# Earlier layer-0 weights and first tables in the prologue of a four-layer graph kernel

### What is the reference?

```python
def _L0_gnn_ref(x, adj, W, b):
    h_N = jnp.matmul(adj, x)
    h_cat = jnp.concatenate([x, h_N], axis=-1)
    return jnp.maximum(jnp.einsum('nd,od->no', h_cat, W) + b, 0.0)
...
def _L1_gnn_ref(z, dist_matrix, W, B, mu, sigma):
    h = z @ W + B
    mask = (dist_matrix < CUTOFF) & ~jnp.eye(N, dtype=bool)
    r = jnp.where(mask, dist_matrix, 1.0)
    sens = jnp.exp(-(1.0 / r - 1.0 / mu[0]) ** 2 / (2.0 * sigma[0] ** 2))
    return jnp.where(mask, sens, 0.0) @ h
...
h = jnp.maximum(_layernorm(x, axis=-1), 0.0)
x = x + _L0_gnn_ref(h, adj, L0_gnn_W, L0_gnn_b)
h = jnp.maximum(_layernorm(x, axis=-1), 0.0)
x = x + _L1_gnn_ref(h, adj, L1_gnn_W, L1_gnn_B, L1_gnn_mu, L1_gnn_sigma)
...
```

### What does the change do?

An earlier wait for the first weights, a later one for the rest, two copies moved.

The loads of `W0n` and `W0x` join the first group of parameter loads (`par_f`, now five), in front of the others on ScalarE's queue. TensorE no longer waits for the other parameters before block 0 but before block 1. VectorE copies the tables 0 and 1 between the second and the third group of row statistics. VectorE and TensorE wait for five loads, where it was three, before the first attention weights.

```diff
--- before.py
+++ after.py
@@ -382,7 +382,7 @@
         @block.tensor
         def _(pe):
             pe.wait_ge(consts, 3)
-            pe.wait_ge(par_f, 3 * 16)
+            pe.wait_ge(par_f, 5 * 16)
             pe.wait_ge(wf_ok, 2)
             for e in range(2):
                 mm = nc.tensor.matmul(bank(6)[:, 2 * e * P:2 * (e + 1) * P], Wf[:, e * P:(e + 1) * P], wf_rep,
@@ -514,7 +514,6 @@
                     pe.wait_ge(x_new[1], i)
                 turn_result(1, i)
 
-            pe.wait_ge(par_in, 12 * 16)
             turn_first(0)
             turn_first(1)
             first_table(0)
@@ -527,6 +526,7 @@
                     first_table(c + AHEAD)
                 logit_terms(c)
 
+            pe.wait_ge(par_in, 10 * 16)
             for b in range(1, NB):
                 for c in range(NC):
                     if c == 0:
@@ -714,10 +714,10 @@
         @block.scalar
         def _(act):
             nc.scalar.preload_act_table_set("natural_log_exp_and_others")
-            for dst, src in ((Wf, wf), (wf2_c, wf2.unsqueeze(1)), (wf1_c, wf1.unsqueeze(1))):
+            for dst, src in ((Wf, wf), (wf2_c, wf2.unsqueeze(1)), (wf1_c, wf1.unsqueeze(1)),
+                             (W0n, w0T[P:2 * P, :]), (W0x, w0T[0:P, :])):
                 act.dma_start(dst, src).then_inc(par_f, 16)
-            for dst, src in ((W0x, w0T[0:P, :]), (W0n, w0T[P:2 * P, :]), (W1, w1),
-                             (b1_bc, b1.partition_broadcast(P)),
+            for dst, src in ((W1, w1), (b1_bc, b1.partition_broadcast(P)),
                              (b0_c, b0.unsqueeze(1)), (b31_c, b31.unsqueeze(1)),
                              (mu_c, mu.partition_broadcast(P)), (sg_c, sigma.partition_broadcast(P)),
                              (bf1_c, bf1.partition_broadcast(P)), (bf2_c, bf2.partition_broadcast(P)),
@@ -1019,15 +1019,21 @@
                 dve.wait_ge(s_stat, 7 * i + 6)
                 nc.vector.tensor_scalar(var0[:, g], var0[:, g], EPS, None, ALU.add).then_inc(s_stat, 1)
 
+            def first_table(b):
+                dve.wait_ge(s_gmm, b + 1)
+                nc.vector.tensor_copy(block_cols(Ga_flat, b), bank(4 + b % 2)).then_inc(s_g, 1)
+
             first_stats(0)
             dve.wait_ge(consts, 3)
-            dve.wait_ge(par_f, 3 * 16)
+            dve.wait_ge(par_f, 5 * 16)
             nc.vector.tensor_scalar(wf_rep[:, 0:P], ident[:, :], 0.0, wf2_c, ALU.mult, ALU.add).then_inc(wf_ok, 1)
             nc.vector.tensor_scalar(wf_rep[:, P:2 * P], ident[:, :], 0.0, wf1_c, ALU.mult, ALU.add).then_inc(wf_ok, 1)
             first_stats(1)
+            first_table(0)
+            first_table(1)
             first_stats(2)
             first_stats(3)
-            dve.wait_ge(par_in, 12 * 16)
+            dve.wait_ge(par_in, 10 * 16)
             nc.vector.reciprocal(imu_c, mu_c).then_inc(dconst, 1)
             nc.vector.tensor_tensor(sg2_c, sg_c, sg_c, ALU.mult).then_inc(dconst, 1)
             dve.wait_ge(dconst, 2)
@@ -1044,10 +1050,6 @@
             def logit_terms(b):
                 dve.wait_ge(f2_mm, b + 1)
                 nc.vector.tensor_scalar(block_cols(f2_bc, b), bank(6), bf2_c, None, ALU.add).then_inc(f2_ok, 1)
-
-            def first_table(b):
-                dve.wait_ge(s_gmm, b + 1)
-                nc.vector.tensor_copy(block_cols(Ga_flat, b), bank(4 + b % 2)).then_inc(s_g, 1)
 
             def row_stats(L, b):
                 hold(dve, (x_new[L], b + 1))
@@ -1128,8 +1130,6 @@
                 add_rows(1, i)
                 row_stats(1, i)
 
-            first_table(0)
-            first_table(1)
             for c in range(NC):
                 degree_adds(c)
                 if c + AHEAD < NC:
```

### What does the profiler show before the change?

The page is one execution under the profiler, slowest core; times in us unless marked ns, Lnnn a source line. Parts: engine busy times, 40 slices in busy tenths (PEclk is TensorE's granted clock), DMA queues, the critical chain, the costliest instruction groups (busy, mean ns, idle before and its releaser), DMA issues.

```text
span 1782.8 us, 16449 instructions
## 1 busy us (share of the span) xinstructions
PE 1650.5 (93%) x5715; PEld 936.3 (53%) x5732; DVE 1312.1 (74%) x1255; ACT 1015.0 (57%) x819; POOL 320.3 (18%) x241
## 2 busy tenths in 40 slices
PE   6979999999897588898888999999999999999998
PEld 4634444444443477787777865444444444444443
DVE  4798877789879999999999913212399999953331
ACT  3588888887999988889878721000244544400000
POOL 1000000000205102120121212000001011057770
PEclk9999999999998799999999999999999999999999
DMA  9788888887664244454443549888500000199993
GB/s 328 249 283 306 274 291 275 288 287 265 206 212 142 94 149 170 148 208 171 172 164 149 178 169 315 282 281 278 189 0 0 12 0 12 31 327 359 366 363 132
DMA packets 158573, 362.11 MB, mean 203 GB/s; under 512 B 8481, under 2 KB 17569, under 8 KB 154289
## 3 DMA queue, kind: packets, MB, share of 16 engines
q1 hardware_dynamic: 112466, 276.86, 44.5%
q10 hardware_dynamic: 40176, 69.74, 11.9%
q0 software_dynamic: 5872, 14.75, 2.5%
HBM read 355.01 MB, written 6.31 MB: 203 GB/s over the span
## 4 chain that ended last, share of the span: by engine, by line
PE 58%; DVE 19%; issue 12%; ACT 9%; DMA 1%; SPq 0%; POOL 0%; DVEq 0%; ACTq 0%; POOLq 0%
PE ps L461 22%; PE ps L435 11%; PE ps L448 10%; DVE work L1256 6%; PE ps L669 4%; DVE adj_ring L1178 3%; DVE adj_ring L1175 3%; ACT adj_ring L850 3%; PE ps L566 3%; DVE work L1260 1%; ACT work L860 1%; ACT work L828 1%; ACT work_small L828 1%; PE ps L493 1%; DVE work L1119 1%
## 5 line engine op out<-in xcount | busy, mean ns | idle before, releaser
L669 PE MATMUL ps<-work 128*128 128x512 f32 x512 | 261.7, 593 | 1.8 <-issue 0.7
L435 PE MATMUL ps<-adj_ring,table_a 128*128 128x512 f32 x512 | 231.3, 598 | 1.9 <-DMA adj_ring<-in_adjT 1.6
L574 PE MATMUL ps<-work,table_a 128*128 128x256 f32 x1024 | 227.9, 382 | 2.6 <-ACT table_a L766 2.6
L461 PE MATMUL ps<-adj_ring,table_a 128*128 128x512 f32 x512 | 221.3, 593 | 0.8 <-ACT table_a L946 0.7
L448 PE MATMUL ps<-work,table_b 128*128 128x512 f32 x432 | 201.3, 614 | 14.6 <-ACT work L808 14.6
L574 PEld LDWEIGHTS ps<-work,table_a 128*128 128x128 f32 x1024 | 193.6, 191 | 28.0 <-ACT table_a L766 2.9
L566 PE MATMUL ps<-ident,adj_ring 128*128 128x128 f32 x1024 | 136.3, 290 | 70.3 <-ACT work L860 41.3
L461 PE MATMUL ps<-adj_ring,table_b 128*128 128x512 f32 x448 | 195.8, 594 | 0.0
L566 PEld LDWEIGHTS ps<-ident,adj_ring 128*128 128x128 f32 x1024 | 121.4, 149 | 94.3 <-ACT work L860 49.3
L1349 POOL TENSOR_TENSOR small<-small,columns 128x4 f32<-128x4 f32 x16 | 57.9, 3620 | 628.8 <-DVE small L1070 628.8
L461 PEld LDWEIGHTS ps<-adj_ring,table_a 128*128 128x128 f32 x512 | 96.8, 190 | 119.9 <-issue 119.8
(11 more groups left out here) (171 smaller groups left out, 2195.2 us busy)
## 6 DMA issues: line engine op xcount, KB each, us to landing
adj_ring<-in_adjT SPq DMA_DIRECT2D x184, 1024.0 KB, 6.8
adj_ring<-in_adjT ACTq DMA_DIRECT2D x64, 1024.0 KB, 5.7
adj_ring<-in_adj SPq DMA_DIRECT2D x32, 2048.0 KB, 7.8
work<-in_adjT SPq DMA_DIRECT2D x8, 1024.0 KB, 9.9
work<-in_inlT SPq DMA_DIRECT2D x8, 512.0 KB, 12.1
x_feat<-in_x SPq DMA_DIRECT2D x4, 512.0 KB, 9.6
f_bc<-f_row SPq DMA_DIRECT2D x1, 2048.0 KB
table_plain<-h_stage POOLq DMA_DIRECT2D x8, 256.0 KB, 6.0
```

Source lines behind the costliest of these rows:

```text
L435: mm = nc.tensor.matmul(bank(0), Ga[:, CT * c + k, :], A[:, n % STREAMS, k * BW:(k + 1) * BW], start=False, stop=c == NC - 1 and k == CT - 1)
L461: mm = nc.tensor.matmul(acc(b), G[:, CT * c + k, :], src(c, k), start=(c == 0 and k == 0), stop=(c == NC - 1 and k == CT - 1))
L574: mm = nc.tensor.matmul(acc2[:, h * 256:(h + 1) * 256], Ga[:, j, :], src[:, j - NT // 2 * part, :], start=j == 0, stop=j == NT - 1)
L669: nc.tensor.matmul(bank(b), z_st[u], zT[:, j * BW:(j + 1) * BW], start=True, stop=False)
```

### How fast was the old version?

| | |
|---|---|
| median of 3 runs | 1789.81 us (1788.95 to 1790.82) |
| profiled execution, its own time | 1784.49 us |
| its span | 1782.8 us |
| PE busy | 1650.5 us (93%) |
| DVE busy | 1312.1 us (74%) |
| ACT busy | 1015.0 us (57%) |
| shares of the chain that ended last | PE 58%, DVE 19%, issue 12%, ACT 9%, DMA 1% |

### What happened to the run time?

Run time stayed within half a per cent, down by 0.27%.

| | before | after |
|---|---|---|
| median of 14 executions each | 1790.24 us (1786.3 to 1792.32) | 1785.01 us (1780.98 to 1788.83) |
| ratio, 95% interval | | 0.9973 (0.9963 to 0.9983) |
| profiled execution, its own time | 1784.49 us | 1784.75 us |
| its span | 1782.8 us | 1783.1 us |

The medians differ by 5.2 us; by the ratio the changed kernel is faster by 0.27%, and the interval of the ratio makes that 3.0 to 6.6 us. The two profiled executions are equally long, and that is the first thing to understand: the one of before is 5.8 us quicker than the median of its kernel, and quicker than each of the 14 executions of the table; the one of after is like its median. Single executions of one kernel differ here by more than the change is worth, so a lead has to be read where it arises, not from the spans.

The account below looks back on a forecast made before the run. The prediction took the start to be bound by waits and the rest to follow block 0's chunks, with VectorE nearly full. Its terms, -7.5 + 2 + 0.5 = -5 us, led to 1784.6 us, range 1781.5 to 1788.3 us.

Parts of the forecast that it names:

- 7.5 us gained: Prologue: with both waits taken out, chunk 0 starts near 19.3 us instead of 26.80, 7.5 us earlier.
- TensorE's slow early pace: Prologue: early matmuls run at about half the later pace and chunk 0 partly falls there; 1 to 3 us back.
- the late attention copy: Block 0, chunk 1: VectorE's first attention copy, near 31 us, gates TensorE; up to 1 us lost, 0.5 in the sum.
- The start of chunk 0: Block 0: turned rows and both tables done near 18.5 us, so chunk 0 starts near 19.3 us.
- the added wait for the first weights: Start of the kernel: two more loads in the first group lengthen VectorE's 1.04 us wait by 0.5 to 1 us.
- The late part of x: Prologue: raw loads issued earlier may delay x's last part, putting the attention copy later than 31 us; up to 1 us lost.
- The lead passes on: After the prologue: VectorE, busy 26.10 of 30 us late in block 0, moves along and passes most of the shift on.
- The strongest rival: After the prologue: VectorE loses the slack, raw loads hit streamed chunks, added wait costs 1 us: 1790.8 us; no separate chance.

### Why was the prediction right, and which of its terms were off?

**The outcome and its main cause.** The changed kernel took 1785.01 us against 1790.24 us, ratio 0.9973 (0.9963 to 0.9983); a second comparison of the same two gave 1786.31 against 1789.42 us, ratio 0.9992 (0.9982 to 1.0003), which alone does not exclude that nothing was gained. The prediction was 1784.6 us (its sum, 5 us off the 1789.8 us known then, gives 1784.8). The cause is the prologue: TensorE no longer waits for all parameters (first transposes at 12.78 us where they began at 19.28) and VectorE copies the first two tables before it waits for the last part of x, so the first chunk of adjacency starts at 19.9 to 22.7 us where it started at 26.8 to 28.5 us. By chunk 2, 4.5 us of it are left (44.2 us before, 39.7 us after, means of three traces each), 4.3 us at 400 us and 3.0 us at the end; the medians of the two comparisons differ by 5.2 and 3.1 us.

**The sum came out better than its terms.** The forecast was 7.5 us gained, of which 2 us go back to TensorE's slow early pace and 0.5 us to the late attention copy: 5 us in all. On the means of three traces each, chunk 0 starts 6.0 us earlier, with 1.2 us already lost to the slow pace, and 1.4 us more is lost up to chunk 2, all of it in one of the three traces. So the pace cost less and the copy more than forecast; that the two balance is luck.

**Both halves are needed: shown in the traces, by the times for one half only.** The prediction took out two waits together and gave no price for either alone. With the earlier waits but the copies left behind the last statistics, the kernel took 1797.24 us, 7.8 us more than the 1789.42 us of before in that comparison: both tables were multiplied by 18.5 us while VectorE waited for x until 30.94 us. With the copies moved and the waits left, it took 1786.81 us, and chunk 2 started only 0.9 us earlier on average, where with the whole change it starts 4.5 us earlier. But the changed kernel's 1786.31 us in that comparison are not clearly below 1786.81 us: the times do not show what the earlier waits add to the moved copies.

**The start of chunk 0: right in one of three traces of the changed kernel.** Forecast 19.3 us; 19.91 us in the first trace, 22.7 and 22.5 us in the two others. One step that was too small is the added wait for the first weights. It was expected to grow by 0.5 to 1 us and left out of the sum; VectorE waited 1.93 us there in the first trace and 3.10 us in the second, where it was 1.04 us before. The attention weights stand behind it on TensorE, and the second group of statistics on VectorE, so all that follows is later. This explains 1.1 of the 2.8 us between the first two traces (first transposes at 12.78 and 13.91 us); the rest is the clock, below.

**TensorE's slower early pace: the size about right, the reason not.** 1 to 3 us were taken off because chunk 0 would fall into the stretch in which matmuls took about twice as long. That stretch was not bound to its time: before, 16 table matmuls from 21.09 us took 4.09 us; in the first trace of the changed kernel eight from 14.80 us took 1.27 us. Chunk 0's own matmuls ran at full pace in all three traces (3.60 us for eight). What came instead, in the second and third trace, is a new slow stretch ahead of chunk 0, behind a gap of 1.8 us in TensorE's work (1.5 us in the first trace): 14 matmuls took 4.5 us, where they took 2.8 us in the first trace. So the term was 1.8 us in two traces and nothing in the first, and that it comes near the forecast is luck.

**The late part of x: the term that was mis-sized.** The prediction named it: ScalarE's first loads for the second layer (the raw loads), issued earlier, may delay the last part of x, and with it VectorE's copy of the attention terms, near 31 us or later, for which TensorE waits in chunk 1. It allowed up to 1 us for it. Measured: the part landed 6.6 us later (28.96 against 22.35 us) and the copy came at 34.32 us. In the first trace this cost 2.59 us of idle TensorE and then 1.5 us more for four matmuls at the lower clock (3.42 against 1.88 us), so that 7.0 us of lead became 2.5: 4.5 us, where up to 1 was allowed. In the other two traces chunk 0 had started late enough to find the copy done, and the same delay cost nothing directly. The early chunk 0 of the first trace and the late one of the others meet one limit: in the second trace the copy (34.20 us) was done just before TensorE came to it, and chunk 2 began at 39.16 us; so a chunk 0 earlier than 22.7 us cannot bring chunk 2 much below 39 us (an estimate from these two starts). That the raw loads cause it is shown: with them issued later, the last part of x was there at 24.19 us, the copy came at 29.56 us, TensorE did not wait, and the kernel took 1781.75 us (six executions), ratio 0.9953 (0.9938 to 0.9968) to the kernel before. The Trainium skill ("DMA: Bandwidth & Descriptors", Issuing engines are not separate DMA queues) says that transfers issued from different engines run on the same 16 DMA engines and interleave. The run agrees: 2 MB put on ScalarE's queue 5 us sooner delayed 0.5 MB on SyncE's.

**The lead passes on: right up to 480 us.** Late in block 0 VectorE was busy 26.10 of 30 us before, and the prediction let it move along. In the first trace the lead was 2.46 us at chunk 2 and still 2.46 us late in block 0, and 3.0 us at 150 us; on the means of three traces each it was 4.5 us at chunk 2 and 4.3 us at 400 us. The strongest rival, in which VectorE and the streamed chunks eat all of it (1790.8 us), did not come.

**What was not seen at all.** Between 480 and 600 us an execution loses either nothing or 3 to 4 us, when TensorE's lower granted clock falls on the head of a gapless run of matmuls (479 to 484 us: 0.66 in the first trace after, 1.00 in the first before), and again near 600 us. Two of three traces of before, all three of after, one of two with only the copies moved and the one with later raw loads have it; the one with the earlier waits alone has not. In the seven that lose, the mean granted clock over the first 5 us of that run is 0.66 to 0.70, in the three that don't it is 1.00. The loss does not need the change (whether the change makes it more frequent is not shown), but it makes two single executions useless for a difference of 5 us: the first pair of profiles differed by 0.3 us.

**Left open.** Whether the exact gain is nearer 3 or 5 us: two comparisons of the same kernels gave 5.2 and 3.1 us by the medians, 0.27% and 0.08% by the ratios. With the copies alone moved the median fell by 2.6 us where the traces show under 1 us, which is nearly as much as the whole change brought in that comparison, and with later raw loads it fell by 3.3 to 4.6 us below the changed kernel where the traces show 1.3 to 2.5 us in the prologue and 0.5 to 1.1 us at 400 us.

### What carries over to other kernels?

When a wait is moved forward, look at what else moves with it: here the loads that ScalarE issues behind its early work came 5 us sooner and pushed the very transfer on which the next step hung back by 5.5 us (means of three traces each). An early result is worth only what its consumer can take, so move the consumer's copy ahead of its long wait in the same step; the earlier waits alone cost 7.8 us. And for a gain of some microseconds compare where the same instruction starts at several times in several traces of each kernel, since the spans of two single executions can hide it.

### What did the runs show of the hardware?

- After 2.6 us without work TensorE's mean granted clock was 0.55 over the next 3.8 us; the wait cost 4.5 us in all (chunk 1 to chunk 2 took 12.74 us, where it is 8.22 us in the other traces).
- Loads of one queue delayed one of another: 2 MB of raw loads issued at 15.4 us instead of 20.6 us moved the landing of a 0.5 MB part of x from 22.4 to 29.0 us; with the changed kernel's raw loads issued from 25.6 us on it landed at 24.2 us.
- The landing of two small weight loads (64 KB each) at the head of a busy start varied between executions by more than 1 us (VectorE's wait for them ended between 10.05 and 11.45 us in the five traces of kernels that load them first).
- The late part of one and the same kernel is 0 or 3 to 4 us longer, by where the lower clock of TensorE falls: 0.66 to 0.70 over the first 5 us of one run of matmuls in the seven traces that lose, 1.00 in the three that don't.
